# Two expert layers and a query pass re-ordered, on one core

**Profiler page.** One profiled execution on the slowest core, in us unless ns is written; L12 is line 12 of the kernel. 1 busy time (PEld: TensorE's weight loads), 2 busy tenths in 40 slices (PEclk: granted clock), 3 DMA queues, 4 the chain that ended last, 5 costly groups with the idle time before them and its releaser, 6 DMA issues.

```text
span 903.4 us, 13372 instructions
## 1 busy us (share of the span) xinstructions
PE 585.2 (65%) x3153; PEld 354.0 (39%) x3155; DVE 437.9 (48%) x1722; ACT 327.4 (36%) x711; POOL 383.4 (42%) x639
## 2 busy tenths in 40 slices
PE   2577721124657542777888996247999999999500
PEld 1344411113434331333334444134666666656400
DVE  2686536676222223888526656682333333323175
ACT  3666310011322221444435551023444444444253
POOL 2121130000888872233001111006888888878422
PEclk9677565558897995878979997568999999999855
DMA  6000056001223225000000000001111111111243
GB/s 150 0 25 24 26 173 277 0 0 8 40 37 39 36 33 148 24 24 1 1 1 24 13 24 24 12 0 30 40 41 41 41 41 41 40 35 41 72 131 103
DMA packets 50672, 42.02 MB, mean 47 GB/s; under 512 B 12337, under 2 KB 46762, under 8 KB 50122
## 3 DMA queue, kind: packets, MB, share of 16 engines
q1 hardware_dynamic: 38938, 25.55, 9.2%
q0 software_dynamic: 10816, 15.74, 8.2%
q10 hardware_dynamic: 880, 0.27, 0.1%
HBM read 26.13 MB, written 15.42 MB: 46 GB/s over the span
## 4 chain that ended last, share of the span: by engine, by line
PE 48%; DVE 16%; issue 14%; POOL 9%; ACT 6%; DMA 5%; POOLq 1%; ACTq 1%; DVEq 0%; SPq 0%
PE bank L1740 7%; PE bank L1757 7%; PE bank L1742 7%; PE bank L1749 3%; POOL sum_dram L655 3%; POOL rstd L662 2%; PE bank L1638 2%; PE bank L1644 2%; DMA sum_dram<-arena,scur 2%; PE bank L1657 2%; POOL pgate L628 2%; PE bank L1572 1%; PE bank L1449 1%; ACT xnf L749 1%; DVE arena L1117 1%
## 5 line engine op out<-in xcount | busy, mean ns | idle before, releaser
L662 POOL TENSOR_TENSOR rstd<-ve,mhalf 128x4 f32<-128x4 f32 x40 | 54.2, 1355 | 214.9 <-DVE ve L1182 175.8
L1397 DVE TENSOR_TENSOR arena<-arena,bank 128x512 f32<-128x512 f32 x71 | 48.9, 688 | 125.5 <-PE bank L1742 99.0
L704 POOL DMA_INDIRECT y_dram<-arena,scur x71 | 72.2, 1016 | 13.7 <-issue 3.5
L1740 PE MATMUL bank<-wgu,arena 128*128 x142 | 75.7, 615 | 1.6 <-ACT arena L893 1.2
L1757 PE MATMUL bank<-w,arena 128*128 x568 | 75.2, 275 | 0.9 <-DVE arena L1402 0.6
L695 POOL DMA_INDIRECT arena<-x3row_dram,gcur x71 | 70.9, 999 | 10.2 <-POOL pgate L628 0.5
L1742 PE MATMUL bank<-wgu,arena 128*128 x142 | 73.2, 597 | 0.0
L1757 PEld LDWEIGHTS bank<-w,arena 128*128 128x128 f32 x568 | 69.0, 192 | 1.3 <-issue 1.3
L628 POOL TENSOR_TENSOR pgate<-ones 128x1 f32<-128x1 f32 x206 | 57.4, 279 | 19.2 <-DMA sum_dram<-arena,scur 5.6
L901 ACT ACTIVATE arena<-bank 128x512 f32<-128x512 f32 x71 | 42.4, 597 | 51.9 <-PE bank L1749 30.5
L896 ACT ACTIVATE arena<-bank 128x512 f32<-128x512 f32 x71 | 42.4, 597 | 45.6 <-PE bank L1740 38.7
(11 more groups left out here) (303 smaller groups left out, 1280.1 us busy)
## 6 DMA issues: line engine op xcount, KB each, us to landing
wgu<-in_wgu SPq DMA_DIRECT2D x1, 4096.0 KB, 12.2
xnf<-y_dram SPq DMA_DIRECT2D x16, 256.0 KB, 3.1
X<-in_x SPq DMA_DIRECT2D x8, 256.0 KB, 5.3
x1row_dram<-row SPq DMA_DIRECT2D x8, 256.0 KB, 2.4
sum_dram<-zero POOLq DMA_DIRECT2D x8, 256.0 KB, 5.7
w<-in_w SPq DMA_DIRECT2D x1, 2048.0 KB, 16.7
acc<-sum_dram SPq DMA_DIRECT2D x8, 256.0 KB, 2.9
w<-in_wd SPq DMA_DIRECT2D x1, 2048.0 KB, 10.1
```

The lines of the kernel that those rows point to most:

```text
L662: nc.gpsimd.tensor_tensor(rstd[:, u], ve[:, u], mhalf[:, 0:J], ALU.pow).then_inc(done, 1)
L704: nc.gpsimd.indirect_dma_start(y_dram, bass.IndirectOffsetOnAxis(ap=scur[:, o.ring:o.ring + 1].bitcast(U32), axis=0), yr[:, o.ring], None) ...
L1397: nc.vector.tensor_tensor(gl[:, m.pair], sgl[:, m.pair], bank[3 + m.pair][:], ALU.mult).then_inc(f_gated, 1)
L1740: nc.tensor.matmul(bank[1 + m.pair][:], xrT[:, m.pair], wgu[:, ds(e, 1), 0:H1].rearrange("p o n -> p (o n)"), start=True, stop=True).then_ ...
```

**Old kernel.**

| what | value |
|---|---|
| time, median of 3 runs | 909.21 us (905.92 to 913.15) |
| the profiled execution | 905.24 us, its span 903.4 us |
| TensorE busy over the span | 585.2 us (65%) |
| GpSimd busy over the span | 383.4 us (42%) |
| query pass, 480 to 550 us: TensorE busy, granted clock | 62.20 of 70 us, 1.00 |
| second expert layer, 680 to 760 us: TensorE busy, granted clock | 79.92 of 80 us, 1.00 |
| the same stretch: GpSimd, ScalarE, VectorE busy | 68.72, 36.68, 24.21 us |
| ScalarE eviction of 128x512 there (line 901), mean of one | 597 ns |
| GpSimd issue of a gather or a store there (lines 695, 704), mean of one | 998 and 1018 ns |

**Computes.**

```python
# L0_ffn: each of 8 experts takes its 512 best tokens (of 4096)
top_vals, token_idx = jax.lax.top_k(scores, capacity)
token_w = jax.nn.softmax(top_vals, axis=-1)
xg = x_flat[token_idx]
h = silu(einsum('eic,ehc->eih', xg, W1)) * einsum('eic,ehc->eih', xg, W3)   # H = 256
y = einsum('eih,ech->eic', h, W2) * token_w[..., None]
out = zeros_like(x_flat).at[token_idx.reshape(-1)].add(y.reshape(-1, c))
...
# L1_attn: 8 heads of 16, q and k expanded to (1, x, x*x/sqrt 2)
out = (q @ kv_state) / max(q @ k_sum, EPS);  y = out @ w_out
...
# L1_ffn: each token takes 2 of 8 experts
gated = silu(flat @ Wg[e]) * (flat @ Wu[e])                                  # H = 512
output = output + combine[:, e:e + 1] * (gated @ Wd[e])
...
x = x + layernorm(layer(layernorm(x)))        # for each of the four layers
```

**Patch.** In the first expert layer the hardware loop becomes straight code, GpSimd gathers in turns of four tiles up to two experts ahead of its adds, 12 gather buffers and 8 result buffers replace 4 and 4, and the index columns are read in place, without copies and without the small gate operations on GpSimd. In the second layer ScalarE copies the expert's gate and up weights (128 x 1024) into a double buffer, and TensorE uses them as the stationary operand, 128 columns at a time, so that the products come out with the hidden index on the partitions; the turn of the gated product and its copy are gone, the turn of the tokens runs two tiles ahead, and GpSimd's part is straight code. In the query pass, the turn and projection of a group's outputs move into the iteration after, the logits go to another bank, and VectorE's copy of the second half of the outputs stands earlier. The diff, cut:

```diff
+XG = 12
...
-        glT = part(2048, 2 * H1).rearrange("p (u n) -> p u n", u=2)
+        wnow = small(0, 4 * H1).rearrange("p (u n) -> p u n", u=2)
         xr = part(3072, 4 * D).rearrange("p (u n) -> p u n", u=4)
-        xrT = part(3584, 2 * D).rearrange("p (u n) -> p u n", u=2)
+        xrT = part(2048, 4 * D).rearrange("p (u n) -> p u n", u=4)
...
-        xg = small(0, 544).rearrange("p (k n) -> p k n", k=4)
+        xg = part(0, XG * ROWS).rearrange("p (k n) -> p k n", k=XG)
...
-        yw = small(2336, 512).rearrange("p (k n) -> p k n", k=4)
+        yw = part(XG * ROWS, 8 * D).rearrange("p (k n) -> p k n", k=8)
...
+        def straight(count, step, lead, lag):
+            for s in range(-lead, count + lag):
+                step(lambda d: Tile(0, s + d) if 0 <= s + d < count else None)
...
-            def route0(at):
-                n = at(3)
-                if n:
-                    if early(n, 4):
-                        pc.wait()
-                        pc.mark(nc.gpsimd.tensor_copy(gcur[:, n.ring:n.ring + 1],
-                                                      idx[:, ds(n.lap, 1), n.ring:n.ring + 1].rearrange("p o k -> p (o k)")))
-                    else:
-
-                        pool.wait_ge(c_xtps, LEAD + n.n - 3)
-                        pool.wait_ge(c_wk, LEAD + n.n - 3)
-                    pool_gate(0)
-                    nc.gpsimd.indirect_dma_start(xg[:, n.ring], None, x1row_dram,
-                                                 bass.IndirectOffsetOnAxis(ap=gcur[:, n.ring:n.ring + 1].bitcast(U32), axis=0)
-                                                 ).then_inc(c_xg[n.ring], 16)
-                o = at(-3)
-                if o:
-                    if o.ring == 0 and not early(o, 4):
-
-                        for k in range(4):
-                            pool.wait_ge(c_acc[k], 16 * o.lap)
-                    pool.wait_ge(c_yw, LEAD + o.n + 1)
-                    pool_gate(1)
-                    nc.gpsimd.indirect_dma_start(sum_dram, bass.IndirectOffsetOnAxis(ap=scur[:, o.ring:o.ring + 1].bitcast(U32),
+            def gather0(e):
+                for k in range(4):
+                    n = 4 * e + k
+                    if n >= XG:
+                        pool.wait_ge(c_yw, LEAD + n - XG + 1)
+                    nc.gpsimd.indirect_dma_start(xg[:, n % XG], None, x1row_dram,
+                                                 bass.IndirectOffsetOnAxis(ap=idx[:, e, k:k + 1].bitcast(U32), axis=0)
+                                                 ).then_inc(c_xg[n % 8], 16)
+
+            def add0(e):
+                if e > 0:
+
+                    for k in range(4):
+                        pool.wait_ge(c_acc[k], 16 * e)
+                for k in range(4):
+                    n = 4 * e + k
+                    pool.wait_ge(c_yw, LEAD + n + 1)
+                    nc.gpsimd.indirect_dma_start(sum_dram, bass.IndirectOffsetOnAxis(ap=idx[:, e, k:k + 1].bitcast(U32),
                                                                                      axis=0),
-                                                 yw[:, o.ring], None, compute_op=ALU.add).then_inc(c_acc[o.ring], 16)
-            pipeline(pool, T, route0, 3, 3, pc, 2)
+                                                 yw[:, n % 8], None, compute_op=ALU.add).then_inc(c_acc[k], 16)
+            gather0(0)
+            gather0(1)
+            for e in range(E0):
+                add0(e)
+                if e + 2 < E0:
+                    gather0(e + 2)
...
-                    pc.wait()
-                    pc.mark(nc.gpsimd.tensor_copy(gcur[:, n.ring:n.ring + 1], gidx1[:, ds(n.n, 1)]))
-                    pool_gate(0)
                     nc.gpsimd.indirect_dma_start(xr[:, n.ring], None, x3row_dram,
-                                                 bass.IndirectOffsetOnAxis(ap=gcur[:, n.ring:n.ring + 1].bitcast(U32), axis=0)
+                                                 bass.IndirectOffsetOnAxis(ap=gidx1[:, n.n:n.n + 1].bitcast(U32), axis=0)
                                                  ).then_inc(f_x[n.ring], 16)
                 o = at(-3)
                 if o:
-                    pc.wait()
                     pool.wait_ge(f_yr, LEAD + o.n + 1)
-                    pc.mark(nc.gpsimd.tensor_copy(scur[:, o.ring:o.ring + 1], sidx1[:, ds(o.n, 1)]))
-                    pool_gate(1)
-                    nc.gpsimd.indirect_dma_start(y_dram, bass.IndirectOffsetOnAxis(ap=scur[:, o.ring:o.ring + 1].bitcast(U32),
+                    nc.gpsimd.indirect_dma_start(y_dram, bass.IndirectOffsetOnAxis(ap=sidx1[:, o.n:o.n + 1].bitcast(U32),
                                                                                    axis=0),
                                                  yr[:, o.ring], None).then_inc(f_st[o.ring], 16)
-            pipeline(pool, NT, route, 3, 3, pc, 4)
+            straight(NT, route, 3, 3)
...
+                if m:
+                    act.wait_ge(q_otps, LEAD + m.n + 1)
+                    nc.scalar.activation(oT[:], bank[6][:], ACT.Copy).then_inc(q_ot, 1)
...
+            act.wait_ge(s_w1, LEAD + 32)
+            act.wait_ge(r_lists, LEAD + 1)
+
             def move(at):
-                n, m, o = at(1), at(0), at(-1)
-                if n:
-                    act.wait_ge(f_xtps, LEAD + n.n + 1)
-                    if not early(n, 2):
-                        act.wait_ge(f_up, LEAD + n.n - 1)
-                    nc.scalar.activation(xrT[:, n.pair], bank[(0, 7)[n.pair]][:, 0:D], ACT.Copy).then_inc(f_xt, 1)
+                k, m = at(2), at(0)
+                if k:
+                    act.wait_ge(f_xtps, LEAD + k.n + 1)
+                    if not early(k, 4):
+                        act.wait_ge(f_up, LEAD + k.n - 3)
+                    nc.scalar.activation(xrT[:, k.ring], bank[(0, 7)[k.pair]][:, 0:D], ACT.Copy).then_inc(f_xt, 1)
                 if m:
                     act.wait_ge(f_gate, LEAD + m.n + 1)
                     nc.scalar.activation(sgl[:, m.pair], bank[1 + m.pair][:], ACT.Silu).then_inc(f_silu, 1)
-                if o:
-                    act.wait_ge(f_gtps, LEAD + o.n + 1)
-                    if not early(o, 2):
-                        act.wait_ge(f_y, LEAD + o.n - 1)
-                    nc.scalar.activation(glT[:, o.pair], bank[5][:], ACT.Copy).then_inc(f_gt, 1)
-            pipeline(act, NT, move, 1, 1)
+                if k:
+                    e = act.value_load(fti[0:1, ds(k.n, 1)], min_val=0, max_val=E1 - 1)
+                    if not early(k, 2):
+                        act.wait_ge(f_up, LEAD + k.n - 1)
+                    nc.scalar.activation(wnow[:, k.pair], wgu[:, ds(e, 1)].rearrange("p o n -> p (o n)"),
+                                         ACT.Copy).then_inc(f_w, 1)
+            pipeline(act, NT, move, 2, 0)
...
-            dve.wait_ge(c_idx, LEAD + 16)
-
             def gated0(at):
-                n, m, o = at(4), at(0), at(-2)
+                m, o = at(0), at(-2)
                 if m:
-
-                    dve.wait_ge(c_xg[m.ring], 16 * m.lap + 16)
-                    if n:
-                        nc.vector.tensor_copy(gcur[:, n.ring:n.ring + 1],
-                                              idx[:, ds(n.lap, 1), n.ring:n.ring + 1].rearrange("p o k -> p (o k)"))
-                    if not early(m, 4):
-                        dve.wait_ge(c_yw, LEAD + m.n - 3)
-                    nc.vector.tensor_copy(wk[:, m.ring:m.ring + 1], xg[:, m.ring, ds(m.lap + D, 1)]).then_inc(c_wk, 1)
                     dve.wait_ge(c_sg, LEAD + m.n + 1)
                     if not early(m, 2):
                         dve.wait_ge(c_gtps, LEAD + m.n - 1)
                     nc.vector.tensor_tensor(gg[:, m.pair], sg[:, m.pair], bank[2 + m.pair][:, H0:], ALU.mult).then_inc(c_gg, 1)
                 if o:
                     dve.wait_ge(c_y, LEAD + o.n + 1)
-                    if not early(o, 4):
-                        dve.wait_ge(c_acc[o.ring], 16 * o.lap)
-                    nc.vector.tensor_copy(scur[:, o.ring:o.ring + 1],
-                                          idx[:, ds(o.lap, 1), o.ring:o.ring + 1].rearrange("p o k -> p (o k)"))
-                    nc.vector.tensor_scalar(yw[:, o.ring], bank[6 + o.pair][:, 0:D], wk[:, o.ring:o.ring + 1], None,
-                                            ALU.mult).then_inc(c_yw, 1)
-            pipeline(dve, T, gated0, 0, 2)
+                    dve.wait_ge(c_xg[o.n % 8], 16 * (o.n // 8) + 16)
+                    if not early(o, 8):
+                        dve.wait_ge(c_acc[o.ring], 16 * (o.lap - 1))
+                    nc.vector.tensor_scalar(yw[:, o.n % 8], bank[6 + o.pair][:, 0:D],
+                                            xg[:, o.n % XG, D + o.lap:D + o.lap + 1], None, ALU.mult).then_inc(c_yw, 1)
+            straight(T, gated0, 0, 2)
...
                     rise(0)
+                if m:
+                    pe.wait_ge(q_o, LEAD + 2 * m.n + 2)
+                    for j in range(J):
```

(94 more changed lines are left out.)

**Effect.** New time over old: 0.941, so faster.

The changed kernel takes 856.0 us (median of 4 runs, 854.22 to 858.95) against 911.18 us of the kernel before (median of 4, 905.92 to 914.65): a ratio of 0.941, 95% interval 0.937 to 0.946. By the ratio 53.5 us came off. The two profiled executions have spans of 903.4 and 854.9 us, 48.5 us apart; the profiled one of before was among its fastest.

The account below looks back on a forecast made before the run. TensorE was taken to bound the second expert layer and GpSimd the first. Gains of 26 us (second layer), 10 us (first layer) and 1 us (query pass) sum to 37 us: 909 - 37 = 872 us, between 856 and 892 us.

Parts of the forecast that it names:

- the price of TensorE's passes: Second expert layer: sixteen 128-column gate and up passes take 1.79 us per tile, against 1.72 us for four long ones.
- The forecast for that term: Second expert layer: without the gated product's turns (0.43 us), the period falls about 0.36 us, 26 us over 71 tiles.
- The step that was read wrongly: Second expert layer: TensorE, busy for all of 680 to 760 us, sets the pace, with down products 3.23 us apart.
- The first layer was sized at 10 us: First expert layer: GpSimd sets the pace; an expert falls from 14.5 to 11.6 us, counted as 10 us in all.
- the gaps between the issues: First layer, GpSimd: four gathers and four adds are 10.4 us; with gaps an expert was put at 11.6 us.
- The 3.4 us per expert: First layer, GpSimd: of an expert's 14.5 us, 3.4 us are a wait for the sums to land, which the next gathers cover.
- the first and the last experts: First layer: the last two have no gathers as cover and eight gathers precede the first add, so 10 us, not 20.
- The query pass was sized at 1 us: Query pass, TensorE busy for 62.2 of 70 us: the change gains 1 us.
- the reason given: Query pass: the later projection takes waits out, but the logits now wait for the next group's residual; 1 us gained.
- The strongest way to the other side: Second layer: ScalarE needs 3.5 us per tile and sets the pace, adding 19 us, about 918 us; slower by over 1%: 0.04.

**Why the prediction came out right, and short.**

The forecast was 872 us, between 856 and 892 us. Measured were 856.0 us, at the very edge of the range. The direction held, and so did the price of TensorE's passes; the gain, 53.5 us by the ratio, was sized at 37 us, and what set the pace of the second expert layer was read wrongly.

**The main cause.** The second expert layer's period, the time per tile, fell from 3.22 to 2.77 us per tile, 31 us of the 48.5 us between the two traces. With this part alone the kernel took 873.66 us, a ratio of 0.959. TensorE's side of it came as forecast: without the turns of the gated product, 0.43 us, and with sixteen narrow passes in 1.79 us for four wide ones in 1.72 us, a fall of 0.36 us. The runs have TensorE's need fall by 0.37 us, from 3.14 us (measured with GpSimd relieved and all else as before) to 2.77 us. The forecast for that term was 26 us; the rest is the point after next.

**Narrow passes cost almost the same per column as wide ones here.** A pass of 128 columns came every 0.112 us, one of 512 columns every 0.43 us, a difference of 4% per column. The Trainium skill (TensorE: Matmul & The Clock Gate, Back-to-back issue gap) gives about 81 ns per matmul at 128 columns and about 131 ns at 512 for a stream of weight loads and matmuls. An estimate from that page's figures is that the narrow passes would have cost about 2.5 times as much per column; this case's float32 trace does not agree, and the measurement decides.

**The step that was read wrongly.** The prediction took TensorE as the pacemaker of the second layer because it was busy all the time, and mentioned GpSimd's lost copies and gates in passing. With GpSimd's loop, copies and gates put back and all else changed, the period was 3.231 us and the time 890.73 us, 34.7 us above the changed kernel. In the kernel before, GpSimd's issues, copies and gates had followed each other at 3.24 us per tile with almost no wait, just above the 3.14 us that TensorE needs (the period with GpSimd's part alone). So 0.08 of the 0.09 us per tile that the forecast lacked were GpSimd's, and without GpSimd's part the forecast of this term would have been wrong altogether. That the change relieved GpSimd as well was in the prediction, but no part of its sum; that the term came near is in so far luck. Each half was needed; neither gives much alone.

**The first layer was sized at 10 us and gave 13.3 us in the traces** (alone a ratio of 0.980). The mechanism, GpSimd as pacemaker, held: an expert takes 12.65 us where nothing but its issues counts, instead of 14.5 us. Of these 1.85 us the gates are 0.7 us (with gates put back an expert takes 13.3 us), and the landing, now covered by four gathers, is 1.1 to 1.2 us (with gathers and adds in turns it takes 13.7 to 13.9 us). The term that was mis-sized is the gaps between the issues: the prediction added 1.2 us of them to 10.4 us of gathers and adds and put an expert at 11.6 us, but each of the eight issues has 0.30 us of idle time ahead of it, 2.4 us in all. The 3.4 us per expert, read from the chain as a wait for the sums, were mostly not idle either. The border of two experts in the kernel before, on GpSimd:

```profile
275.86 1.60 POOL L655 DMA_INDIRECT sum_dram<-arena,scur  x1 [0.17 <-issue]
276.92 0.77 POOL L628 TENSOR_TENSOR pgate<-ones 128x1 f32<-128x1 f32 x1
277.84 1.00 POOL L644 DMA_INDIRECT arena<-x1row_dram,gcur  x1 [0.15 <-issue]
279.52 0.19 POOL L628 TENSOR_TENSOR pgate<-ones 128x1 f32<-128x1 f32 x1 [0.68 <-DMA sum_dram<-arena,scur]
280.23 1.60 POOL L655 DMA_INDIRECT sum_dram<-arena,scur  x1 [0.51 <-issue]
```

The add itself, a gate and a gather lie in them, and from the gather to the next add are 2.39 us, 1.0 us more than elsewhere in the same layer. And of the 20 us that 2.9 us per expert would have given, 10 us were taken off for the first and the last experts. But the last step, with no gathers left, got 1.85 us shorter too, and the way from the first gather to the first add lost nothing: the seven steps from expert to expert gave 11.5 us, and the start 1.7 us. A saving per expert sized too large and ends sized too dear partly cancelled. The 1.7 us at the start go with the clock rather than with the change: with the same first layer and TensorE's granted clock at 0.50 and 0.74 in the stretches from 4 to 8 and from 8 to 12 us after the first gather, instead of 0.65 and 1.00, two other kernels took 108.8 us for the layer instead of 106.2 us. The kernel before ran there at 0.50 and 0.82, so the change itself is worth 10.7 to 13.3 us.

**The query pass was sized at 1 us.** Its stretch, from its first products (the first rise) to the first step of the routing, is 4.1 us shorter in the changed kernel, but a group in the steady part takes 12.51 us against 12.56 us: waits of 0.55 and 0.69 us became waits of 0.44 and 0.78 us. So the reason given held. Most of the 4.1 us goes with TensorE's granted clock, which was higher in the first groups than before; the views of both kernels by stretch, from the first rise on (before, then after):

```profile
442.00:455.00 13.00, 9.87 (x68) 4.89 (x72) 3.84 (x10) 4.13 (x8) 0.00 (x0) 0.79 0.00 0
455.00:470.00 15.00, 13.68 (x61) 3.80 (x62) 2.30 (x7) 6.08 (x11) 0.00 (x0) 0.73 0.01 2
```

```profile
431.00:444.00 13.00, 9.60 (x70) 3.97 (x62) 3.78 (x10) 4.13 (x8) 0.00 (x0) 0.96 0.00 1
444.00:459.00 15.00, 13.45 (x72) 4.18 (x71) 2.31 (x7) 7.07 (x13) 0.00 (x0) 0.80 0.00 0
```

The columns are the stretch, its length, busy time and count of TensorE, weight loads, VectorE, ScalarE and GpSimd, and then the granted clock, 0.79 and 0.73 before, 0.96 and 0.80 after. Other kernels tell the change and the clock apart. Counted from the very start of the first rise, the clock was 0.76 in the first 13 us and 0.75 in the next 15 us before, and 0.95 and 0.81 after. At 0.76 and 0.75 four kernels with the new query pass took 126.7 to 126.8 us for the stretch, and three with the old query pass, at 0.76 or 0.77 and 0.75, took 128.3 to 128.5 us. So the change itself gave 1.6 us. At 1.00 in both, the upper of the clock's two levels (2.4 GHz), the same new code took 121.5 us. With the query pass's part alone the kernel came to 0.995 of before (0.991 to 0.999). So 2.5 us here, and up to 2.6 us in the first layer, of the 48.5 us between the two traces go with the clock and not with the change.

**The strongest way to the other side** was ScalarE as the new pacemaker through its register load and wide copy, at 2.6 us. The copy takes 0.97 us from start to start, and with a second one per tile the period was still 2.784 us. It was far from happening.

The profiled execution of before, 905.24 us, lay about 6 us under the median of before; that accounts for the 5 us between the 48.5 us of the traces and the 53.5 us of the ratio.

**What to carry to other kernels.**

Before pricing what a change takes off a fully busy engine, look for a second engine whose operations follow each other without a gap over the same period: its busy share may read 86%, as the small gaps between issues don't count, and if its own time per step is that of the busy engine, it takes the gain unless it is relieved in the same change. A wait that the chain names is worth only the part in which the engine behind it stands idle, so read that from the engine's own timeline. Where one change takes a wait out of a tight group of engines, ask which wait was hidden behind it; in the query pass 1.24 us of old waits left 1.22 us of new ones. And before a stage's microseconds are put down to a change, look at the same stage in other kernels that have the same code there, with the granted clock beside it: the same query pass took between 121.5 and 126.8 us.

**What the runs showed of the hardware.**

One small operation on GpSimd between two indirect DMA issues cost far less than its length: gates of 0.2 to 0.8 us lengthened the way from an issue to the next by 0.08 us. Two did not: in the second layer a store and the gather behind it are 1.29 us apart with nothing between them (698.64 to 699.93 us in the changed kernel) and 1.64 us with a copy of 0.20 us and a gate of 0.19 us (701.57 to 703.21 us with them put back). ScalarE starts an operation before the last one has ended: 2.95 us of lengths fit into 2.79 us, with a 128x128 eviction of 0.26 us taking 0.16 us of the pace. An indirect DMA that adds 128 rows holds GpSimd for 1.6 us and a gather of 128 rows of like width for 1.0 us, and 0.30 us pass before the next issue.

The part ahead of the change is not steady: in the traces of these kernels the first gather begins between 223.7 and 233.0 us, though the code up to it is the same. In the stretch from 60 to 100 us the granted clock was 0.68 in the changed kernel (first gather at 224.6 us) and 0.62 in the one with the query pass's waits moved (233.0 us). A gain of a few us in one stage is therefore read from that stage and not from the whole time.
